# The spill of a staging buffer of ranks, issued one write earlier on ACT

## The chip, the cores and the metric

The kernel runs on one core of a Trainium2 chip. TensorE (PE) multiplies, VectorE (DVE) and ScalarE (ACT) work on tiles in on-chip memory, SyncE (SP) and ACT issue the large transfers. The metric is device time in microseconds (us), lower is better.

## The reference, cut to what matters

```python
# layer 0: e from x; then
h = adj @ (adj.T @ e)                   # adj is 5120 x 5120, float32
x = layernorm(x + layernorm(h) * gamma + beta + x)
# layer 1
mask = (adj != 0)
rank = jnp.cumsum(mask, axis=1)
k = jnp.minimum(rank[:, -1:], 100.0)
pos = rank - (rank[:, -1:] - k)
w = mask * jnp.where(pos > 0, 0.5 ** (k - pos), 0.0)
x = layernorm(x + w @ (x @ weight) + bias)
```

Each nonzero of `adj` gets a weight that is a power of two by its place in its row, counted from the end. The weights depend on `adj` alone, so the kernel makes them while it streams `adj` for the first layer, keeps them as single bytes, and multiplies by them at the end.

## The kernel before

`adj` is read from memory twice, in tiles of 128 x 2560 float32 (1280 KB). The first pass computes adj.T @ e and makes the weights of one part of the columns by scans along rows. The second pass reads the tiles by chunks of 512 columns, ten chunks of eight tiles each, through a ring of four buffers (`adj`): SP issues the load of a tile when PE is done with the tile four before it (`tiles_used`).

The first four chunks of the second pass (`FULL`) are the **ranked stretch**: there the weights have still to be made. Two chunks are worked at once, a pair of 16 tiles, and there are two pairs. The stretch is cut into 160 **slots**, each for one block of 128 x 512 of `adj`, five to a tile. For each slot

- DVE has made the mask of the tile (line 1058, one instruction for five slots) from the landed tile;
- PE adds to a running count in one of two PSUM banks (lines 673 and 678) and releases ACT (`ranks_made`), then does its four products with `t` for the slot (line 653);
- ACT writes the bank as bytes into a staging buffer (line 848) and releases PE (`ranks_out`). PE's count for a slot waits until ACT has written the slot two before it, since they share a bank.

Ten slots, or two tiles, are a **group** (`GROUP`), so there are 16 groups, 0 to 15, of which each fills one of two staging buffers in turn. The buffers are called by the tensors that they lie in: even groups fill `hi_mid`, odd groups `stage`. When a group is full, ACT issues a **spill** of 640 KB from the buffer to memory, `w_spill` (line 829). The first write of a group waits, besides for its count, until the spill from the same buffer, that of two groups before, has landed (`spilled`); groups 0 and 1 wait for other transfers or none. The order on ACT is that of its code: an instruction that waits holds all behind it. The spill itself waits until all ten writes of its group are done (`ranks_out` against `GROUP * (n + 1)`).

After group 7 (between the pairs) and after group 15 ACT also copies two finished sums out of PSUM (`copy_h`, line 823), and in the second pair it takes four short square roots for the layer norm (line 805). Between the pairs PE turns two blocks (line 598). After the stretch come six chunks without ranks (about 428 to 585 us of the span), mixed with the first units of the final product, and then the rest of that product, for which SP loads the spilled bytes back once all spills have landed.

Of the kernel before, what the change touches and what calls it, by code (L numbers as in the profile page):

```python
# [37 lines left out]
UNITS = BLOCKS // UNIT  # L38
# [32 lines left out]
RANKS = UNIT  # L71
# [4 lines left out]
GROUP = 2 * UNIT  # L76
# [8 lines left out]
FULL = CHUNKS - RANKED  # L85
# [71 lines left out]
def adjacency_layers(  # L157
# [7 lines left out]
    with ctx:  # L165
# [57 lines left out]
        def bank(b, n=1):  # L223
            return psum[:, b * CHUNK:(b + n) * CHUNK]
# [520 lines left out]
        def _(act):  # L745
# [11 lines left out]
            def spill_row(m):  # L757

                act.wait_ge(row_bytes, TURNS * (m + 1))
                nc.scalar.dma_start(row_flat[m // 2 - SPILL_ROW, m % 2, :, :], row_stages[m % 4].bitcast(F32))\  # L760
                    .then_inc(row_spilled[m % 4], 16)

            def write_row_byte(body, i, n, row=None, last_tile=False):
                m, half = 2 * SCANNED * body + i, i % 2
                act.wait_ge(rows_turned, TURNS * m + n + 1)
                at = half * TURNS + n
                if row is not None:
                    to = w_bytes[:, bass.ds(row * (BLOCKS * P) + at * CHUNK, CHUNK)]
                else:
                    to = row_stages[m % 4][:, n * CHUNK:(n + 1) * CHUNK]  # L770
                    if n == 0 and m >= 2 * SPILL_ROW + 4:

                        act.wait_ge(row_spilled[m % 4], 16 * ((m - 2 * SPILL_ROW) // 4))
                nc.scalar.activation(to, bank(turn_bank(i, n, last_tile)), ACT.Relu, bias=odd[:, int(SINGLE[half]):int(SINGLE[half]) + 1])\  # L774
                    .then_inc(row_bytes, 1)
                if row is None and n == 0 and m > 2 * SPILL_ROW:
                    spill_row(m - 1)
# [24 lines left out]
            def std(n, steps, of_step, made):  # L802

                act.wait_ge(of_step, steps)
                nc.scalar.activation(rstd[:, n, :], sums[:, n, :], ACT.Sqrt, bias=eps[:, :], scale=1.0 / D)\
                    .then_inc(made, 1)
# [11 lines left out]
            def copy_h(s):  # L818

                act.wait_ge(tiles_used, A_TILES + (s + 1 if s >= FULL else s // 2 * 2 + 2) * UNITS)  # L820
                if s >= 2:
                    act.wait_ge(h_turned, s - 1)
                nc.scalar.activation(hT[:, side(s)], h_of(s), ACT.Copy).then_inc(hT_copied, 1)

            def spill(n):

                act.wait_ge(ranks_out, GROUP * (n + 1))
                pair, g, place = n // UNITS, n % UNITS, (n + 1) % len(stages)
                nc.scalar.dma_start(w_spill[pair, g, :, :, :].rearrange("p c x -> p (c x)"),
                                    stages[place].rearrange("p c x -> p (c x)").bitcast(F32))\  # L830
                    .then_inc(spilled[place], 16)

            def pair_b(pair):
                for k in range(PAIR_SLOTS):
                    at = PAIR_SLOTS * pair + k
                    n, place = at // GROUP, (at // GROUP + 1) % len(stages)
                    if at % GROUP == 0:
                        if n == 1:

                            for stage_spilled in row_spilled[0:2]:  # L840
                                act.wait_ge(stage_spilled, 16 * 2 * (ROWS - SPILL_ROW) // 4)
                        if n >= 2:

                            act.wait_ge(spilled[place], 16 * (n // 2))

                    act.wait_ge(ranks_made, at + 1)
                    b = k % GROUP // 2
                    nc.scalar.activation(stages[place][:, k % 2, b * CHUNK:(b + 1) * CHUNK], bank(k % 2), ACT.Relu)\  # L848
                        .then_inc(ranks_out, 1)
                    if at < TURNS:  # L850
                        write_row_byte(BODIES - 1, 5, at, last_tile=True)
                    if at == TURNS:
                        spill_row(SCAN_TILES - 1)
                    if at % GROUP == 0 and n:
                        spill(n - 1)
                    for c in range(2):
                        if pair and k == UNIT * (2 + 6 * c) + UNIT - 1:
                            std(0, (2 * pair - 2 + c) * NORM_STEPS + 5, norm_step, std_made)
                        if pair and k == UNIT * (4 + 6 * c) + UNIT - 1:
                            std(1, (2 * pair - 2 + c) * NORM_STEPS + 14, norm_step, std_made)  # L860
# [18 lines left out]

            for pair in range(FULL // 2):  # L880
                pair_b(pair)
                if pair == FULL // 2 - 1:
                    spill(FULL * RANKS * UNITS // GROUP - 1)
                for c in range(2):
                    copy_h(2 * pair + c)

# [311 lines left out]
```

## Time and profile before

| | us |
|---|---|
| median of three runs | 690.37 |
| the three runs | 684.92, 690.37, 690.44 |
| the profiled execution, its time | 686.32 |
| its span | 684.4 |

| engine | busy us | share of the span |
|---|---|---|
| PE | 657.8 | 96% |
| DVE | 462.6 | 68% |
| ACT | 369.1 | 54% |

The span runs from the first to the last instruction of the execution that was profiled; its time is 1.9 us longer. All times in the rows are counted from the start of the span. The ranked stretch lies at about 283 to 428 us. TensorE's granted clock is full (1.00) in it. The names `Wn.i` below stand for the write of slot i of group n by ACT: `W3.0` is the first write of group 3, `W2.9` the tenth and last of group 2.

### The profile page before, as it was taken

The numbers are of one execution on the slowest core, as the hardware profiler recorded it, in microseconds if no ns is written. First come the engines' busy times: TensorE is split into PE (matmuls) and PEld (weight loads), VectorE is DVE, ScalarE is ACT, GpSimd is POOL, SyncE is SP. The second block draws the span as 40 slices with busy tenths as digits, with TensorE's granted clock in tenths as the row PEclk, the third lists the DMA queues.
The fourth block names the chain that finished last, engine by engine and source line by source line (L and its number), as shares of the span: only waits on it lengthen the run. The fifth ranks groups of instructions, "written<-read, shape, count | busy, mean of one in ns | idle before, by whom it ended". The sixth has DMA issues, their size and how long they took to land.

```text
span 684.4 us, 17581 instructions
## 1 busy us (share of the span) xinstructions
PE 657.8 (96%) x7432; PEld 380.1 (56%) x7432; DVE 462.6 (68%) x493; ACT 369.1 (54%) x516; POOL 25.3 (4%) x59
## 2 busy tenths in 40 slices
PE   8999999999999998799898998999999999999995
PEld 5555555554555555576555555566666666565552
DVE  5999999999999997323335562755515516668884
ACT  2465656665656556766566666331411412577773
POOL 2101000010101000000000000000000000000000
PEclk9999999999999999999999999999999999999998
DMA  9999999999999999599999999999999998735401
GB/s 362 423 424 410 420 420 405 423 397 429 392 426 387 425 403 425 204 363 365 336 346 359 342 363 329 415 399 379 406 414 409 404 395 349 283 121 208 159 1 77
DMA packets 32689, 239.51 MB, mean 350 GB/s; under 512 B 3328, under 2 KB 3712, under 8 KB 11904
## 3 DMA queue, kind: packets, MB, share of 16 engines
q1 hardware_dynamic: 29040, 225.59, 83.5%
q10 hardware_dynamic: 3600, 13.20, 4.7%
q8 instruction: 40, 0.66, 0.4%
q14 instruction: 9, 0.07, 0.0%
HBM read 224.35 MB, written 14.42 MB: 349 GB/s over the span
## 4 chain that ended last, share of the span: by engine, by line
PE 77%; DMA 13%; DVE 5%; ACT 2%; issue 2%; POOL 0%; ACTq 0%; DVEq 0%; POOLq 0%; SPq 0%
PE psum L514 22%; PE psum L653 19%; PE psum L628 17%; DMA w_spill<-hi_mid 8%; PE psum L546 7%; PE psum L543 4%; PE psum L673 3%; PE psum L678 3%; DMA w_spill<-stage 3%; DMA adj<-adj_cols 2%; DMA adj<-adj_rows 2%; DVE halves L936 1%; DVE halves L948 1%; PE psum L482 1%; PE psum L606 1%
## 5 line engine op out<-in xcount | busy, mean ns | idle before, releaser
L653 PE MATMUL psum<-adj,t 128*64 128x256 f32 x1600 | 206.4, 379 | 0.5 <-DMA adj<-adj_cols 0.5
L774 ACT ACTIVATE w_bytes<-psum,odd 128x512 f32 (+1 forms) x200 | 129.7, 685 | 88.6 <-PE psum L546 86.9
L514 PE MATMUL psum<-adj,e_now 128*64 128x512 f32 x640 | 169.8, 594 | 0.9 <-DMA adj<-adj_rows 0.8
L653 PEld LDWEIGHTS psum<-adj,t 128*64 128x64 f32 x1600 | 114.3, 137 | 60.8 <-DMA adj<-adj_cols 1.0
L948 DVE TENSOR_TENSOR_SCAN halves<-halves 128x1280 bf16<-128x1280 bf16 x48 | 137.0, 2854 | 1.7
L1058 DVE TENSOR_SCALAR halves<-adj 128x2560 bf16<-128x2560 f32 x32 | 47.6, 1493 | 81.5 <-DMA adj<-adj_cols 61.3
L628 PE MATMUL psum<-halves,hi_mid 128*64 128x512 bf16 x800 | 100.2, 380 | 1.4 <-DVE halves L1050 1.2
L673 PE MATMUL psum<-halves,rest_w 128*64 128x512 bf16 x312 | 60.9, 380 | 9.2 <-ACT hi_mid L848 7.1
L543 PEld LDWEIGHTS psum<-minus_ident,halves 128*64 128x64 bf16 x960 | 56.8, 110 | 22.5 <-issue 19.6
L546 PEld LDWEIGHTS psum<-big_ident,halves 128*64 128x64 bf16 x960 | 55.5, 110 | 23.7 <-issue 23.1
L628 PEld LDWEIGHTS psum<-halves,hi_mid 128*64 128x64 bf16 x800 | 44.9, 110 | 37.5 <-issue 2.7
L543 PE MATMUL psum<-minus_ident,halves 128*64 128x128 bf16 x960 | 64.6, 219 | 0.4 <-DVE halves L948 0.4
L546 PE MATMUL psum<-big_ident,halves 128*64 128x128 bf16 x960 | 64.7, 219 | 0.0
L848 ACT ACTIVATE hi_mid<-psum 128x512 uint8<-128x512 f32 x80 | 47.2, 596 | 30.4 <-PE psum L678 19.4
L678 PE MATMUL psum<-halves,rank_w 128*64 128x512 bf16 x320 | 62.3, 379 | 0.0
L546 PEld LDWEIGHTS psum<-minus_ident,halves 128*64 128x64 bf16 x960 | 37.4, 110 | 42.9 <-issue 33.0
L848 ACT ACTIVATE stage<-psum 128x512 uint8<-128x512 f32 x80 | 47.5, 597 | 22.1 <-PE psum L678 20.8
L628 PE MATMUL psum<-halves,low 128*64 128x512 bf16 (+1 forms) x480 | 56.8, 344 | 0.0
L936 DVE TENSOR_SCALAR halves<-adj 128x2560 bf16<-128x2560 f32 x32 | 47.4, 1480 | 13.8 <-PE psum L546 13.8
L1013 DVE COPY norm<-psum 128x256 f32<-128x256 f32 x10 | 4.2, 423 | 77.3 <-PE psum L598 77.3
L514 PEld LDWEIGHTS psum<-adj,e_now 128*64 128x64 f32 x640 | 40.4, 137 | 26.4 <-issue 24.6
L816 ACT ACTIVATE halves<-adj 128x2560 uint16<-128x2560 uint8 x21 | 48.9, 2329 | 2.9 <-PE psum L628 1.5
(89 smaller groups left out, 581.2 us busy)
## 6 DMA issues: line engine op xcount, KB each, us to landing
adj<-adj_cols SPq DMA_DIRECT2D x80, 1280.0 KB, 8.6
adj<-adj_rows SPq DMA_DIRECT2D x64, 1280.0 KB, 9.8
t<-adj_rows SPq DMA_DIRECT2D x16, 1280.0 KB, 9.9
adj<-w_spill SPq DMA_DIRECT2D x8, 1280.0 KB, 5.9
w_spill<-hi_mid ACTq DMA_DIRECT2D x8, 640.0 KB, 10.0
w_spill<-stage ACTq DMA_DIRECT2D x8, 640.0 KB, 8.6
adj<-row_spill SPq DMA_DIRECT2D x2, 1280.0 KB, 7.3
w_bytes<-x_cols SPq DMA_DIRECT2D x1, 1280.0 KB, 6.1
```

Source lines behind the costliest of these rows:

```text
L514: last = nc.tensor.matmul(bank(c // 2)[low_row:low_row + D, :], e_now[:, r, :], a_slot(j % A_RING)[:, k * CHUNK:(k + 1) * CHUNK], start=fi ...
L543: nc.tensor.matmul(to[lo:hi, :], halves[:, SCAN_0 + cols:SCAN_0 + cols + D], minus_ident[:, :], start=True, stop=False)
L546: last = nc.tensor.matmul(to[lo:hi, :], two[:, upper, cols:cols + D], (minus_ident if SINGLE[half] else big_ident)[:, :], start=SINGLE[hal ...
L628: last = nc.tensor.matmul(out_bank[upper * D:(upper + 1) * D, c0:c1], third(part, b), weights_of(place, b, c0, c1, resident), start=first ...
L653: last = nc.tensor.matmul(h_of(s)[upper * D:(upper + 1) * D, :], t[:, block, :], adj[:, tile % RING, at + c0:at + c1], start=block == 0, s ...
L673: nc.tensor.matmul(bank(c)[lo:hi, :], rest_w[:, lo:hi], slot((tile + 3) % RING)[:, i * CHUNK:(i + 1) * CHUNK], start=False, stop=False, sk ...
L678: last = nc.tensor.matmul(bank(c)[lo:hi, :], rank_w[:, lo:hi], slot((tile + 3) % RING)[:, i * CHUNK:(i + 1) * CHUNK], start=False, stop=Tr ...
L774: nc.scalar.activation(to, bank(turn_bank(i, n, last_tile)), ACT.Relu, bias=odd[:, int(SINGLE[half]):int(SINGLE[half]) + 1])\
L816: nc.scalar.activation(weights_to(u), bytes_of(u), ACT.Copy, scale=128.0).then_inc(w_by_act, 1)
L848: nc.scalar.activation(stages[place][:, k % 2, b * CHUNK:(b + 1) * CHUNK], bank(k % 2), ACT.Relu)\
L936: nc.vector.tensor_scalar(two[:, :, cols].rearrange("p two (b k) -> p b two k", k=D), a_slot(j % A_RING).rearrange(by_two, two=2, k=D), 0. ...
L948: scanned = nc.vector.tensor_tensor_scan(scan, odds, evens, start, ALU.add, ALU.add)
```

## The change

ACT issues the spill of group n right behind the group's tenth write Wn.9, where before it came behind the first write of the next group, W(n+1).0. The last spill, that of group 15, stood behind its tenth write already, by a line of its own after the loop; that line goes. The number of instructions, their waits and sizes stay the same, and those of PE, DVE, SP and POOL stand in the same order.

```diff
                     if at == TURNS:
                         spill_row(SCAN_TILES - 1)
-                    if at % GROUP == 0 and n:
-                        spill(n - 1)
+                    if at % GROUP == GROUP - 1:
+                        spill(n)
...
             for pair in range(FULL // 2):
                 pair_b(pair)
-                if pair == FULL // 2 - 1:
-                    spill(FULL * RANKS * UNITS // GROUP - 1)
                 for c in range(2):
                     copy_h(2 * pair + c)
```

On ACT, in groups 4 and 5 of the stretch, this stood before. `ranks_made` is PE's release, `spilled0` and `spilled1` are the landings of the spills of the two buffers, `ranks_out` counts ACT's own finished writes:

```order
L848 ACTIVATE hi_mid<-psum 128x512 [waits ranks_made,spilled1]
L829 DMA w_spill<-stage 128x1280 [waits ranks_out]
L848 ACTIVATE hi_mid<-psum 128x512 [waits ranks_made] x9
L848 ACTIVATE stage<-psum 128x512 [waits ranks_made,spilled0]
L829 DMA w_spill<-hi_mid 128x1280 [waits ranks_out]
```

And at the same place after the change:

```order
L829 DMA w_spill<-stage 128x1280 [waits ranks_out]
L848 ACTIVATE hi_mid<-psum 128x512 [waits ranks_made,spilled1]
L848 ACTIVATE hi_mid<-psum 128x512 [waits ranks_made] x9
L829 DMA w_spill<-hi_mid 128x1280 [waits ranks_out]
L848 ACTIVATE stage<-psum 128x512 [waits ranks_made,spilled0]
```

The spill has moved ahead of the one write that waits for the other buffer's spill.

Between the pairs, groups 7 and 8 on ACT, before:

```order
L848 ACTIVATE stage<-psum 128x512 [waits ranks_made] x9
L823 ACTIVATE hT<-psum 128x256 [waits tiles_used] x2
L848 ACTIVATE hi_mid<-psum 128x512 [waits ranks_made,spilled1]
L829 DMA w_spill<-stage 128x1280 [waits ranks_out]
L848 ACTIVATE hi_mid<-psum 128x512 [waits ranks_made] x9
```

and after:

```order
L848 ACTIVATE stage<-psum 128x512 [waits ranks_made] x9
L829 DMA w_spill<-stage 128x1280 [waits ranks_out]
L823 ACTIVATE hT<-psum 128x256 [waits tiles_used] x2
L848 ACTIVATE hi_mid<-psum 128x512 [waits ranks_made,spilled1]
L848 ACTIVATE hi_mid<-psum 128x512 [waits ranks_made] x9
```

Here the spill has also moved ahead of the two copies.

## Rows read from the trace of the kernel before

**Rows 1.** The page's chain that ended last, by engine

```profile
PE 77%; DMA 13%; DVE 5%; ACT 2%; issue 2%; POOL 0%; ACTq 0%; DVEq 0%; POOLq 0%; SPq 0%
```

**Rows 2.** Waits, 283 to 428 us: engine, line, waited for, us in total, times, longest

```profile
DVE halves L1058 <- DMA adj<-adj_cols: 61.3, 24, 5.9
...
ACT hi_mid L848 <- DMA w_spill<-hi_mid: 10.9, 5, 2.8
...
ACT stage L848 <- DMA w_spill<-stage: 1.1, 2, 0.6
```

**Rows 3.** Timeline of ACT, groups 0 and 1: start, us, what, idle before

```profile
288.76 0.60 ACT L848 ACTIVATE hi_mid<-psum 128x512 uint8<-128x512 f32 x1 [0.27 <-PE psum L678]
289.71 0.60 ACT L848 ACTIVATE stage<-psum 128x512 uint8<-128x512 f32 x1 [0.35 <-PE psum L678]
289.74 0.33 ACTq L829 DMA_DIRECT2D w_spill<-hi_mid  x1
290.49 0.60 ACT L848 ACTIVATE stage<-psum 128x512 uint8<-128x512 f32 x1 [0.18 <-PE psum L678]
...
297.40 0.60 ACT L848 ACTIVATE stage<-psum 128x512 uint8<-128x512 f32 x1 [0.27 <-PE psum L678]
```

**Rows 4.** Timeline of ACT, the end of group 5 and the start of group 6

```profile
333.21 0.60 ACT L848 ACTIVATE stage<-psum 128x512 uint8<-128x512 f32 x1 [0.27 <-PE psum L678]
336.47 0.60 ACT L848 ACTIVATE hi_mid<-psum 128x512 uint8<-128x512 f32 x1 [2.65 <-DMA w_spill<-hi_mid]
336.47 0.33 ACTq L829 DMA_DIRECT2D w_spill<-stage  x1
...
337.78 0.60 ACT L848 ACTIVATE hi_mid<-psum 128x512 uint8<-128x512 f32 x1 [0.23 <-PE psum L678]
```

**Rows 5.** Chain in order of time, four spills of groups on time or nearly: start, us

```profile
298.35 8.91 DMA w_spill<-stage
307.28 9.92 DMA w_spill<-hi_mid
...
325.59 10.85 DMA w_spill<-hi_mid
...
344.77 9.81 DMA w_spill<-hi_mid
```

**Rows 6.** Line 829, 383 to 400 us (spills 383.1, 391.7), then 420 to 429 (420.2, 428.5)

```profile
DMA to landing us min/median/max: 8.3/8.8/9.4
...
DMA to landing us min/median/max: 10.1/10.5/10.9
```

**Rows 7.** Timeline, all engines, the end of group 15

```profile
427.87 0.60 ACT L848 ACTIVATE stage<-psum 128x512 uint8<-128x512 f32 x1 [0.27 <-PE psum L678]
...
428.44 0.33 SPq L348 DMA_DIRECT2D adj<-adj_cols  x1
428.50 0.34 ACTq L829 DMA_DIRECT2D w_spill<-stage  x1
428.94 0.38 ACT L823 ACTIVATE hT<-psum 128x256 f32<-128x256 f32 x1 [0.48 <-ACT stage L848]
```

**Rows 8.** Line 829, 289 to 428.6 us: all 16 spills, issue to landing

```profile
DMA to landing us min/median/max: 7.4/9.6/10.9
```

**Rows 9.** Windows: stretch, us, busy of five engines, clock, DMA share, GB/s

```profile
253.00:270.00 17.00, 15.81 (x214) 9.22 (x212) 13.23 (x8) 8.51 (x14) 0.00 (x0) 1.00 1.01 424
283.00:428.00 145.00, 135.81 (x1245) 82.33 (x1246) 62.61 (x72) 93.27 (x163) 0.00 (x0) 1.00 0.96 344
...
307.00:345.00 38.00, 35.13 (x326) 21.31 (x323) 13.30 (x9) 23.82 (x41) 0.00 (x0) 1.00 0.96 356
```

**Rows 10.** Line 348, 283 to 428 us: the 31 loads of tiles, issue to landing

```profile
DMA to landing us min/median/max: 6.0/8.9/10.2
```

**Rows 11.** Timeline of ACT, group 8, a slot after PE turned two blocks

```profile
359.22 0.60 ACT L848 ACTIVATE hi_mid<-psum 128x512 uint8<-128x512 f32 x1 [0.97 <-PE psum L678]
```

**Rows 12.** Timeline of DVE, a mask that starts as its tile lands

```profile
354.64 1.49 DVE L1058 TENSOR_SCALAR halves<-adj 128x2560 bf16<-128x2560 f32 x1 [3.30 <-DMA adj<-adj_cols]
```

## Prediction

> **What bounds the kernel now.** I read the page's chain first. It is PE for 77% of the span, and DMA holds 13% [rows 1], more than DVE and ACT together. Then I read the waits of the ranked stretch. DVE waits longest, for loads, but PE never waits for a mask there, so that idle time is room. What counts is ACT waiting for spills to land, 10.9 + 1.1 us in 7 waits [rows 2], because PE's counts wait for ACT's writes in turn. How much of it reaches PE is taken from the rhythm.
>
> The rhythm is in the timeline of ACT. Undisturbed, a slot takes 0.863 us (from 290.49 to 297.40 there are 8 slots in 6.91 us) [rows 3], so a group takes 8.63 us. From the tenth write of group 0 (288.76 [rows 3]) to that of group 15 (427.87 [rows 7]) there are 150 slots, 139.11 us, where the rhythm alone needs 129.45. The difference is 9.66. Of it PE's turning between the pairs takes 0.70 (0.97 of idle time where 0.27 is usual, [rows 11] against [rows 3]). **So 9.0 us are lost, 1.3% of the span, and that is all that the change can give back at this place.**
>
> How one loss arises is seen at group 6 [rows 4]. W5.9 starts at 333.21. W6.0 waits for the spill of group 4, issued at 325.59, 10.85 us on its way [rows 5], and starts at 336.47, 3.26 us behind W5.9. The third write of the group comes at 337.78, where the rhythm would have put it at 333.21 + 3 x 0.863 = 335.80. So 1.98 us are lost, and a first write may come 3.26 - 1.98 = 1.28 us behind the tenth one before it without harm: PE has the other bank to fill meanwhile.
>
> **The change part by part.** It moves 15 of 16 issues, and each issue is one instruction of 0.33 us [rows 3].
>
> *When a spill goes out.* Before, it went out 0.02 us behind the start of the next first write, which is 0.95 to 0.98 us behind the start of the tenth write when nothing is late [rows 3], and 3.26 when it is [rows 4]. After, it stands where the last spill stands today, which was issued at 428.50, 0.63 us behind the start of its tenth write [rows 7] (0.60 of writing, 0.03 until the issue). It no longer waits behind a first write that is itself held by the other buffer.
>
> *The room that a spill has.* A spill of group n must be down when W(n+2).0 is due, at most 8.63 + 1.28 = 9.91 us behind Wn.9. Before, the room was 9.91 - 0.97 = 8.94 us. After, it is 9.91 - 0.63 = 9.28 us, plus what PE lost at W(n+1).0, because that loss moves the due time and no longer moves the issue. In short: loss(n+2) = landing(n) - 9.28 - loss(n+1), and nothing where that is negative. Applied to group 6 as it was, the room before gives 10.85 - 8.94 = 1.91 for the 1.98 seen.
>
> *What the issue costs on ACT.* Behind the last spill ACT's next instruction starts at 428.94, 0.47 us behind the end of the write [rows 7]. So an undisturbed first write will start 0.60 + 0.47 = 1.07 us behind the tenth instead of 0.95. That is under the 1.28 that is free, so I put it at nothing. If that cover were gone, it would be 0.12 us times 15, 1.8 us. Queued behind the issue are, besides that write, only the two copies between the pairs, which PE needs five slots later; they cost nothing.
>
> *How long a spill is on its way.* This is the unknown. The landings range from 7.4 to 10.9 us, with a median of 9.6 [rows 8]. After the change every spill is issued at the moment at which a tile ends, beside the load that SP issues then (428.44 and 428.50 [rows 7]), also where the group was late. The rows nearest to that are the spills that went out on time or nearly before, within a slot of a tile's end: 8.91, 9.92, 10.85, 9.81 [rows 5], 8.3, 9.4, 10.1 [rows 6]. The spills that were held back with their first write (such as 336.47 [rows 4]) went out well behind a tile's end, and are left aside. I take the seven in their order and run them through the formula: losses of 0, 0.64, 0.93 (10.85 - 9.28 - 0.64), 0, 0, 0.12, 0.70, which is 2.4 us in seven groups. For the 14 groups that wait, 2 to 15, that is 4.8 us. **The gain is 9.0 - 4.8 = 4.2 us.**
>
> The bounds: landings of 9.28 or less give no loss at all and the whole 9.0 back. At the other end stands the one spill that was issued just as all will be, 10.9 us [rows 6]; with it in every group, losses of 1.6 alternate with none, 7 x 1.6 = 11.2 us, so 2.2 us worse than now. I stay with the seven, because that spill met the loads of the next stretch, which come faster than in the ranked one.
>
> *What the room in the loads covers.* A load is issued when the tile four before it is done, and its mask must be ready three tiles later, 12.95 us; the mask takes 1.49 [rows 12], so a load has 11.46 us. The longest took 10.2 [rows 10]. A load beside a spill can grow by 1.3 us before PE waits. So the loads cost nothing in the sum. With 15 groups a little faster the next stretch starts earlier by the same amount and runs as it did.
>
> *The sum.* Against the profiled execution: a span of 684.4 - 4.2 = 680.2, and a time of 686.3 - 4.2 = 682.1. The median of the runs shown is 4.1 us above that execution, two of three runs at 690.4 and one at 684.9. I state the prediction against the median: 690.4 - 4.2 = **686.2**. The measurement of this kernel can tell about 1%, 6.9 us, from no change.
>
> **The rivals.**
>
> *All stalls go (18%).* For it: half of the undisturbed landings are near or below 9.4. If the spill, by starting earlier and steadily, lands within 9.28, the time is 690.4 - 9.0 = 681.4. Against it: in neighbouring groups the landings grew, 8.91 then 9.92 [rows 5], 8.3 then 9.4 [rows 6], which looks like a queue that fills.
>
> *The transfers are the limit (20%).* The DMA engines are shown busy 96% of the stretch, at 344 GB/s, and at 356 in its quickest long part [rows 9]. The rhythm alone would ask for two tiles and a spill, 2 x 1.311 + 0.655 = 3.28 MB, in 8.63 us, 380 GB/s. If loads with stores cannot pass 356, 15 groups take 49.2 MB / 0.356 = 138.1 us, and only 1.0 us of 139.1 can be had: 689.4. The stalls would then come back as longer landings. Against it: 424 GB/s at 253 to 270 us, where loads and smaller stores run together [rows 9].
> The Trainium skill, "DMA: Bandwidth & Descriptors", section "Where 436 GB/s comes from", says that for transfers between memory and SBUF the memory side, about 358 GB/s a core, is what binds. By that rule, an estimate, the gain would be 139.1 - 49.2 / 0.358 = 1.7 us; the 424 GB/s of this trace disagree with it, and the measurement decides.
>
> *Spill and load issued together slow the spill (16%), the case on the other side.* If every spill takes the 10.9 us of the last one, the loss is 11.2 where it was 9.0, and the time is 692.6. The point from which this decides is 7 x (landing - 9.28) = 9.0, a landing of 10.6 us. For it: it was seen twice, 10.85 and 10.9 [rows 5, 6]. Against it: 8.3 and 8.91 under nearly the same conditions.
> The Trainium skill, "DMA: Bandwidth & Descriptors", section "Issuing engines are not separate DMA queues", says that transfers started by ACT and by SP run on the same 16 DMA engines and interleave. By that rule the spill would share with the load from its first byte, which is the mechanism of this rival; no row here shows the two apart.
>
> *The issue comes no earlier (4%).* If ACT held the spill until more than its own writes was done, all would stay: 690.4. The spill of group 15 speaks against it.
>
> **How the numbers follow.** My forecast has 42%: a gain of 4.2, with its own range from steady landings of 9.6 (losses of 0.32 seven times, 2.2 us, gain 6.8: 683.6) to 10.4 (1.12 seven times, 7.8, gain 1.2: 689.2). The range that should hold the time 8 times in 10 reaches from just beyond the whole 9.0 (680.8) to the case of steady 10.9 (692.6). Faster by over 1% needs nearly all stalls gone: 0.20. Slower by over 1% needs 9.0 + 6.9 = 15.9 us of losses, landings of 9.28 + 15.9 / 7 = 11.6, longer than any in the rows: 0.05. Within 1%: 0.75.
>
> **What would show it.** In the changed kernel's timeline each spill should be issued 0.63 us behind the start of the tenth write, also in groups before a late one, and within 0.1 us of a load. First writes that are not held should start 1.07 us behind the tenth. The waits of ACT for spills should fall from 12.0 us to about 5 to 7, late groups should mostly alternate with punctual ones, and 150 slots should take about 135 us instead of 139.1. PE should still wait for no mask. The prediction is wrong if the median landing leaves 9.2 to 10.4, if the GB/s of the stretch do not rise from 344 to about 354, or if PE starts to wait for loads at the start of the next stretch, near 428 to 440 us.

## The result, and the profile after

The changed kernel takes 677.87 us (median of four runs, 676.73 to 679.57), the kernel before 688.85 (four runs, 684.92 to 690.44). The ratio is 0.9855, with a 95% interval of 0.9821 to 0.9889: 10 to 11 us faster, where 4.2 were forecast and 680.8 was the lower end of the range. All ratios are of fast runs, which leaves out runs more than 1.5% above the fastest of their kernel (one in the row "before again" of the table below, three in "early but coupled").

The profiled execution has a span of 676.1 us and a time of 678.0. The page's chain that ended last, by engine:

```profile
PE 85%; DMA 5%; DVE 4%; ACT 3%; issue 1%; ACTq 0%; DVEq 0%
```

DMA fell from 13% [rows 1] to 5%, and PE took its place. The waits of 283 to 425 us (columns as in [rows 2]):

```profile
DVE halves L1056 <- DMA adj<-adj_cols: 60.0, 25, 6.1
...
ACT stage L848 <- DMA w_spill<-stage: 5.1, 4, 1.7
...
PE psum L673 <- ACT stage L848: 2.0, 3, 0.8
```

ACT waited 12.0 us for spills in 7 waits [rows 2], and now 5.1 us in 4. DVE's wait for loads is as it was, and PE still waits for no mask.

The timeline of ACT at the first issue:

```profile
287.31 0.60 ACT L848 ACTIVATE hi_mid<-psum 128x512 uint8<-128x512 f32 x1 [0.27 <-PE psum L678]
287.94 0.33 ACTq L829 DMA_DIRECT2D w_spill<-hi_mid  x1
288.39 1.24 ACT L848 ACTIVATE stage<-psum 128x512 uint8<-128x512 f32 x2 [0.49 <-PE psum L678]
```

The spill leaves 0.63 us behind the start of the tenth write, and the next group's first write starts 1.08 behind it, both as worked out ahead. One of the three groups that are still held by much, group 11, and the end of group 15:

```profile
374.64 0.60 ACT L848 ACTIVATE hi_mid<-psum 128x512 uint8<-128x512 f32 x1 [0.27 <-PE psum L678]
375.26 0.33 ACTq L829 DMA_DIRECT2D w_spill<-hi_mid  x1
376.80 1.09 ACT L848 ACTIVATE stage<-psum 128x512 uint8<-128x512 f32 x2 [1.56 <-DMA w_spill<-stage]
378.11 0.60 ACT L848 ACTIVATE stage<-psum 128x512 uint8<-128x512 f32 x1 [0.23 <-PE psum L678]
...
420.33 0.60 ACT L848 ACTIVATE stage<-psum 128x512 uint8<-128x512 f32 x1 [0.27 <-PE psum L678]
```

Here the difference from [rows 4] is plain: the spill at 375.26 goes out although the write behind it is held until 376.80. Line 829 in this kernel, all 16 spills, and then the chain's DMA pieces in the stretch:

```profile
DMA to landing us min/median/max: 7.5/8.7/10.2
```

```profile
366.63 10.14 DMA w_spill<-stage
384.78 10.24 DMA w_spill<-stage
403.03 9.92 DMA w_spill<-stage
```

From the tenth write of group 0 to that of group 15 it is 420.33 - 287.31 = 133.02 us, where it was 139.11 [rows 3, 7]. Less 129.45 for the rhythm and 0.70 for PE's turning, 2.9 us are lost in place of 9.0. So of the 8.3 us between the two profiled spans 6.1 come from the ranked stretch. Another 1.45 lie ahead of the first tenth write (287.31 for 288.76), where nothing was changed, and 0.7 behind the last one (255.8 us to the end for 256.5). The other two traces of the kernel before have 255.8 there as well, so the 0.7 is not the change's.

The stretch moved more bytes in the same time (windows, columns as in [rows 9]):

```profile
283.00:422.00 139.00, 136.76 (x1258) 88.04 (x1260) 61.30 (x72) 93.98 (x164) 0.00 (x0) 1.00 0.97 365
```

### The profile page after: what moved, and what is told of

Same layout as the page of the kernel before. It is cut to its first block, busy times and chain, and to the rows that moved or that the text cites. A ratio compares the mean times of both kernels' runs of the same rounds, so it can differ in the third digit from the quotient of the medians.

```text
span 676.1 us, 17581 instructions
## 1 busy us (share of the span) xinstructions
PE 656.2 (97%) x7432; PEld 387.0 (57%) x7432; DVE 462.7 (68%) x493; ACT 369.3 (55%) x516; POOL 25.0 (4%) x59
## 4 chain that ended last, share of the span: by engine, by line
PE 85%; DMA 5%; DVE 4%; ACT 3%; issue 1%; ACTq 0%; DVEq 0%
PE psum L514 23%; PE psum L653 23%; PE psum L628 18%; PE psum L546 8%; DMA w_spill<-stage 4%; PE psum L673 4%; PE psum L678 4%; PE psum L543 4%; DMA low<-small 1%; DVE halves L946 1%; PE psum L606 1%; DVE halves L934 1%; DVE halves L1048 1%; ACT stage L848 1%; ACT w_bytes L774 1%
## 5 line engine op out<-in xcount | busy, mean ns | idle before, releaser
L653 PEld LDWEIGHTS psum<-adj,t 128*64 128x64 f32 x1600 | 116.3, 137 | 58.1 <-issue 0.5
L543 PEld LDWEIGHTS psum<-minus_ident,halves 128*64 128x64 bf16 x960 | 58.0, 110 | 21.8 <-issue 17.6
L546 PEld LDWEIGHTS psum<-minus_ident,halves 128*64 128x64 bf16 x960 | 37.9, 110 | 42.4 <-issue 31.7
```

The source lines that it names most:

```text
L543: nc.tensor.matmul(to[lo:hi, :], halves[:, SCAN_0 + cols:SCAN_0 + cols + D], minus_ident[:, :], start=True, stop=False)
L546: last = nc.tensor.matmul(to[lo:hi, :], two[:, upper, cols:cols + D], (minus_ident if SINGLE[half] else big_ident)[:, :], start=SINGLE[hal ...
L653: last = nc.tensor.matmul(h_of(s)[upper * D:(upper + 1) * D, :], t[:, block, :], adj[:, tile % RING, at + c0:at + c1], start=block == 0, s ...
```

## The experiments

In what follows the **stretch** is the time from the start of the tenth write of group 0 to that of group 15, 150 slots, read from the timeline of ACT, and the **loss** is the stretch less 129.45 and 0.70. Ratios are to the kernel before on the same chip.

| kernel | median us | ratio (95% interval) | stretch | loss | median landing |
|---|---|---|---|---|---|
| before, first trace | 688.85 | | 139.1 | 9.0 | 9.6 |
| before again | 689.49 | 0.9995 (0.9965 to 1.0026) | 138.4 | 8.2 | 9.1 |
| before, third trace | (one run, 689.48) | | 145.2 | 15.0 | 9.4 |
| changed, first trace | 677.87 | 0.9855 (0.9821 to 0.9889) | 133.0 | 2.9 | 8.7 |
| changed again | 678.86 | 0.9840 (0.9806 to 0.9874) | 131.6 | 1.4 | 8.6 |
| changed, third trace | 677.05 | 0.9819 (0.9783 to 0.9854) | 132.2 | 2.0 | 9.2 |
| uncoupled | 679.54 | 0.9865 (0.9830 to 0.9901) | 132.7 | 2.6 | 9.2 |
| early but coupled | 685.44 | 0.9913 (0.9873 to 0.9953) | 137.4 | 7.2 | 8.4 |
| one write later | 697.45 | 1.0136 (1.0083 to 1.0190) | 154.5 | 24.3 | 8.9 |
| half the bytes | 679.79 | 0.9885 (0.9849 to 0.9922) | 133.4 | 3.2 | 8.5 |
| spill in two parts | 702.01 | 1.0221 (1.0161 to 1.0281) | 154.3 | 24.1 | 9.5 |
| load behind the spill | 676.64 | 0.9837 (0.9788 to 0.9886) | 130.9 | 0.7 | 7.8 |
| the same again | 676.92 | 0.9825 (0.9789 to 0.9861) | 130.5 | 0.3 | 7.8 |
| issued by POOL | 689.15 | 0.9990 (0.9958 to 1.0022) | 146.8 | 16.7 | 10.0 |

### The changed kernel and the kernel before, once more

> The changed kernel again, for a second trace and more runs. All theories: faster than before by 8 to 11 us; 150 slots of the ranked stretch in 132 to 134 us; landings of the spills 8 to 9.3 us in the first pair, up to 10.3 in the second.

> The kernel before again, as a null comparison and a second trace. Expected: ratio 1.000 within 0.4%; 150 slots in 138 to 142 us; landings from 7.4 to 11 us. If its losses in the stretch vary by some us between traces, the spread of the times of before (684.9 to 690.4) comes from there.

The time of the changed kernel came as expected. Its stretch of 131.6 us was a little shorter than stated, and its landings, 7.4 to 9.8 us, reached 9.7 in the first pair already. The kernel before came as expected too and lost 8.2 us in an execution of 683.7 us. Its waits in the stretch, again in many groups:

```profile
ACT stage L848 <- DMA w_spill<-stage: 10.6, 7, 2.9
...
ACT hi_mid L848 <- DMA w_spill<-hi_mid: 5.1, 4, 2.0
```

The 23 further runs of the kernel before, taken beside these, spread from 684.2 to 693.7, all 15 runs of the changed kernel from 675.9 to 679.6. A spread of nearly 10 us in one kernel and of under 4 in the other asked for a trace of a slower execution.

> One more trace of the kernel before. If the spread of its times (684 to 694 us) is made in the ranked stretch, then its time less its losses there stays at 675 to 678 us, as in the two traces so far (686.3 with 8.9 lost, 683.7 with 8.2 lost); a slower execution shows 10 us or more lost.

The time was 689.48. The tenth writes of group 0 and of group 15:

```profile
286.63 0.60 ACT L848 ACTIVATE hi_mid<-psum 128x512 uint8<-128x512 f32 x1 [0.27 <-PE psum L678]
...
431.79 0.60 ACT L848 ACTIVATE stage<-psum 128x512 uint8<-128x512 f32 x1 [0.27 <-PE psum L678]
```

Its chain in order of time, four spills in a row:

```profile
296.21 9.06 DMA w_spill<-stage
305.30 9.77 DMA w_spill<-hi_mid
315.10 9.26 DMA w_spill<-stage
324.39 12.96 DMA w_spill<-hi_mid
```

Each starts when the one before it has landed: 296.21 + 9.06 = 305.27, 305.30 + 9.77 = 315.07, and so on. That is the coupling in plain sight: for these groups the period is not 8.63 us but one landing. The last of them took 12.96 us, and the timeline of ACT shows what it cost:

```profile
331.74 0.60 ACT L848 ACTIVATE stage<-psum 128x512 uint8<-128x512 f32 x1 [0.27 <-PE psum L678]
337.37 0.60 ACT L848 ACTIVATE hi_mid<-psum 128x512 uint8<-128x512 f32 x1 [5.04 <-DMA w_spill<-hi_mid]
337.38 0.33 ACTq L829 DMA_DIRECT2D w_spill<-stage  x1
337.87 0.59 ACT L848 ACTIVATE hi_mid<-psum 128x512 uint8<-128x512 f32 x1
339.13 0.60 ACT L848 ACTIVATE hi_mid<-psum 128x512 uint8<-128x512 f32 x1 [0.67 <-PE psum L678]
```

The whole stretch lost 15.0 us there. Time less loss is 686.3 - 9.0 = 677.3, 683.7 - 8.2 = 675.5 and 689.5 - 15.0 = 674.5 for the three traces of before (675 to 678 were expected), and 675.1, 677.8 and 677.5 for the three of the changed kernel. Over all fourteen traces of the table it lies between 674.5 and 678.8, while the loss goes from 0.3 to 24.3. So what differs from kernel to kernel is made in this stretch, and so is, in these three traces, what sets the slower execution of the kernel before apart.

### Uncoupled, but not earlier

```diff
                     if at % GROUP == 0:
+                        if n:
+                            act.wait_ge(ranks_made, at + 1)
+                            spill(n - 1)
...
-                    if at % GROUP == 0 and n:
-                        spill(n - 1)
```

> The spill is issued where an undisturbed one went out before (0.95 us behind the start of the tenth write, once PE has released the next slot), but ahead of the wait for the other buffer's spill: the coupling is gone, the 0.3 us are not gained, and the first write of each group comes 0.1 us too late (1.6 us in all). Theory A (a held first write delayed the next spill, that coupling was the loss, and landings are short once issues are steady, about 8.6 us): stretch of 134 to 136 us, 4 to 6 us faster than before. Theory B (the moment of the issue beside the load makes landings short, and 0.4 us later they are 9.6 us as before): landings stay at 9.3 to 9.8, stretch 137 to 138.5 us, 1 to 2 us faster than before.

The timeline of ACT at group 3:

```profile
314.20 0.60 ACT L851 ACTIVATE stage<-psum 128x512 uint8<-128x512 f32 x1 [0.27 <-PE psum L678]
315.06 0.33 ACTq L829 DMA_DIRECT2D w_spill<-stage  x1
315.86 1.08 ACT L851 ACTIVATE hi_mid<-psum 128x512 uint8<-128x512 f32 x2 [1.06 <-DMA w_spill<-hi_mid]
```

The issue comes 0.86 us behind the tenth write, 0.09 sooner than the undisturbed one before, and is not held although the write behind it is. The stretch took 132.7 us and the time fell by 1.35%: nearly all of the gain with only 0.09 of the 0.32 us by which the changed kernel issues sooner. The gain, 9 us, is well above the 4 to 6 of theory A (stretch of 134 to 136). Theory B's 137 to 138.5 is refuted, though the median landing, 9.2 us, came near its 9.3 to 9.8. The second trace of the kernel before is the fair comparison: a median landing of 9.1 us cost 8.2 us there, and one of 9.2 costs 2.6 here. So it is not that landings must be short; they only must not be added up.

### Early, but coupled

```diff
                     if at % GROUP == GROUP - 1:
+                        if n:
+                            act.wait_ge(spilled[n % len(stages)], 16 * ((n + 1) // 2))
                         spill(n)
```

> The spill is issued right behind the tenth write, as in the changed kernel, but waits in addition for the landing of the other buffer's spill, so that the old coupling is kept and only the 0.3 us and the meeting with the load are new. Theory A (coupling): held groups come back, stretch 136 to 138 us, at most 3 us faster than before. Theory B (moment beside the load): landings 8 to 9.3 us, which never reach the next tenth write, so nothing is held and the stretch takes 132 to 134 us, as in the changed kernel.

The stretch took 137.4 us, with the shortest median landing of all kernels at that place, 8.4. In the first pair no group was held and the kernel ran like the changed one. Then two spills took 9.5 and 11.0 us, and six of the last eight groups were held, as here in ACT's timeline:

```profile
410.43 0.33 ACTq L829 DMA_DIRECT2D w_spill<-stage  x1
410.86 1.08 ACT L848 ACTIVATE hi_mid<-psum 128x512 uint8<-128x512 f32 x2 [2.27 <-DMA w_spill<-hi_mid]
```

Its 12 runs lie between 676.1 and 690.1 us, and two of them (676.1 and 679.0) are about as fast as the changed kernel, presumably because they met no long landing; no trace shows such a run. How much it gains depends on what is compared: the median of all 12 runs is 3.2 us below that of the kernel before beside it (688.68), the ratio of 0.9913, without the three longest runs, stands for 6 us. Either way it is more than theory A's "at most 3 us" and well under the gain of the changed kernel; the stretch is in theory A's range, and theory B's 132 to 134 us is refuted. With the uncoupled kernel this settles the division: the decoupling alone gives nearly all, the 0.3 us alone a third to a half of it, and the two overlap. That the 0.3 us help by making the first held group rarer fits the trace, but was not shown apart.

### One write later

```diff
-                    if at % GROUP == 0 and n:
+                    if at % GROUP == 1 and n:
                         spill(n - 1)
```

> The kernel before with each spill one more write later, behind the second write of the next group. The issue comes about 1.8 us behind the start of the tenth write and still follows a first write that may be held. Coupling theory: the room shrinks from 8.94 to 9.91 - 1.8 = 8.1 us, so that with landings of 8.0 to 9.5 us nearly every group is held: losses of 0.3 to 1 us in 14 groups, a stretch of 140 to 145 us, 2 to 6 us slower than before. Theory that the place beside the load sets the landings: issued 1.2 us behind the load they are 7.5 to 8.3, the losses stay near 9, same time as before within 2 us.

The time rose by 1.4%, and the stretch to 154.5 us, well above the 140 to 145 of the coupling theory; "same time as before" is refuted. The chain in order of time has these pieces:

```profile
317.63 10.09 DMA w_spill<-stage
327.75 9.15 DMA w_spill<-hi_mid
336.94 12.77 DMA w_spill<-stage
```

The landings at 1.2 us behind a load were not 7.5 to 8.3 us but 7.4 to 13.1. The loss grows more steeply than the room shrinks: the issue of an undisturbed spill comes 1.73 us behind the tenth write where it came 0.95 behind it, and these 0.8 us less room cost 15 us of stretch against the first trace. By the third writes of the groups 19.3 of the 24.3 us are lost; the other 5.0 are lost in later slots, in which the granted clock was low (0.51 at 351.6 to 355.6 us). That is taken up further down.

### Half the bytes

```diff
-                nc.scalar.dma_start(w_spill[pair, g, :, :, :].rearrange("p c x -> p (c x)"),
-                                    stages[place].rearrange("p c x -> p (c x)").bitcast(F32))\
+                nc.scalar.dma_start(w_spill[pair, g, :, 0, :], stages[place][:, 0, :].bitcast(F32))\
```

> The kernel before, with only the first of the two chunks of a group spilled, 320 KB for 640 (the final product reads these bytes for both chunks, so its values are not the reference's; its work is the same). Places, waits and coupling stay as before. If a landing beyond the room is what is lost, landings of 6.5 to 8 us lie under 8.94 everywhere, no first write is held, the stretch takes 130 to 131 us, and the time is 8 to 11 us less than before. If PE's loss had another cause than the spill's landing, it stays at 8 us.

The time fell by 1.15%, in the range given, with the issue in its old coupled place. But the stretch was 133.4, not 130 to 131: in the second pair there are still landings over 8.94 us, although the first pair has none until its end. Two spills of 320 KB, issued at 369.0 and at 378.6 us, took

```profile
DMA to landing us min/median/max: 9.6/9.6/9.6
...
DMA to landing us min/median/max: 9.1/9.1/9.1
```

So what was lost is indeed a landing beyond its room, and a landing is not mainly made of the spill's own bytes. The smaller spills also leave the loads more room; the two effects are not apart here.

### The spill in two parts

```diff
+                    if at % GROUP == 5:
+                        spill(n, 0, 3)
                     if at % GROUP == GROUP - 1:
-                        spill(n)
+                        spill(n, 3, UNIT)
```

> The changed kernel with each spill in two: three fifths behind the sixth write of the group, two fifths behind the tenth. The last part is 256 KB and should land in 6.5 to 8 us, so nothing is held: stretch of 130.2 to 131 us, 1.5 to 3 us faster than the changed kernel, 10 to 13 faster than before. Rival: the pieces are shorter in memory (1536 and 1024 bytes) and cost more time of the DMA engines, and ACT issues 16 more; then loads and spills take longer and the time is that of the changed kernel or 1 to 3 us more.

This is the largest miss. The rival was right in kind and far too small: the time is 2.2% above before. Both parts together count for the next write of a buffer, and ACT waited up to 8.0 us at once:

```profile
ACT stage L848 <- DMA w_spill<-stage: 18.7, 3, 8.0
```

Line 829 in this kernel (31 issues within 287 to 443.5 us):

```profile
DMA to landing us min/median/max: 6.2/9.5/23.0
```

A transfer of 256 or 384 KB in pieces of 1 and 1.5 KB had a median of 9.5 us and a longest landing of 23.0; that one is the last spill, which holds no write, and the longest of the others took 16.9. Whether the short pieces or the doubled number of transfers is to blame was not tried apart.

### The load 0.3 us behind the spill

```diff
-            with sp.Fori(1, CHUNKS * UNITS // RING) as turn:
+            for freed in range(FULL * UNITS):
+                sp.wait_ge(tiles_used, A_TILES + freed + 1)
+                if freed % 2 and freed < FULL * UNITS - 1:
+                    sp.wait_ge(ranks_made, UNIT * (freed + 1) + 1)
+                load_tile(cols_flat, (freed + RING) * TILE, freed % RING)
+            with sp.Fori(1 + FULL * UNITS // RING, CHUNKS * UNITS // RING) as turn:
```

> The changed kernel, but SP issues the load that would go out beside a spill about 0.3 us behind it (once PE has the next count ready); all else stays. Coupling theory: it makes no difference, stretch 131.5 to 133.5 us, the time of the changed kernel within 1.5 us. Theory that the order of spill and load sets the landing: spills land 0.5 us or more sooner (mean below 8.2 for 8.6 to 8.8), no group is held, stretch 130.2 to 131 us.

> The changed kernel on the same chip as the next run, for a direct comparison. Expected by all: 677 to 679.5 us, stretch of 131.5 to 133.5 us, one held group in four, each behind a landing of more than 9.28 us.

> The kernel with the load 0.3 us behind the spill again, beside the changed kernel. If the shorter landings of the first look (mean 7.3 us) come from the order, they come again: mean below 7.9, stretch at most 131.3 us, 0.5 to 2 us faster than the changed kernel. If they were chance, mean 8.4 to 8.9 and the same time within 0.5 us.

The timeline of all engines of its second trace shows the order, the spill 0.27 us ahead of the load:

```profile
306.30 0.33 ACTq L834 DMA_DIRECT2D w_spill<-hi_mid  x1
...
306.57 0.33 SPq L348 DMA_DIRECT2D adj<-adj_cols  x1
```

Landings of this kernel, and of the changed kernel beside it on the same chip:

```profile
DMA to landing us min/median/max: 3.8/7.8/9.6
```

```profile
DMA to landing us min/median/max: 7.6/9.2/9.8
```

The landings are shorter both times (means of 7.3 and 7.7 us, for 8.6 to 9.2 in the three traces of the changed kernel), and the stretch, 130.9 and 130.5 us, is all but free of loss. So sending the load behind the spill does shorten the landing, as the rival had it. Whether the order does it, or that the load leaves 0.34 us later, is not apart. The gain of 0.5 to 2 us in time did not come: the medians are 676.92 and 677.05 us, and 1.7 us less in the stretch is not more than the runs of either spread (675.7 to 678.8 and 675.9 to 679.5). It is at best the equal of the changed kernel in what these runs can tell. For the changed kernel the expectation held: four of 14 groups lost time (0.14 to 0.55 us each), all behind a landing of more than 9.28 us.

### The spills issued by POOL

```diff
+            for n in range(FULL * RANKS * UNITS // GROUP):
+                pair, g, place = n // UNITS, n % UNITS, (n + 1) % len(stages)
+                pool.wait_ge(ranks_out, GROUP * (n + 1))
+                nc.gpsimd.dma_start(w_spill[pair, g, :, :, :].rearrange("p c x -> p (c x)"),
...
-                    if at % GROUP == GROUP - 1:
-                        spill(n)
```

> The changed kernel with the spills issued by POOL, which has nothing else to do there, behind the same tenth write. Coupling theory: POOL holds no write and is held by none, ACT's first writes come 0.92 us behind the tenth instead of 1.07, and what is left is the landing: if POOL's path is no slower than ACT's, stretch of 131 to 133 us, the time of the changed kernel within 1.5 us. Rival: POOL writes its descriptors in software, so that the transfer starts 1 us or more later and a landing of 9.5 to 10.5 us holds every second group: stretch 134 to 138 us, 2 to 6 us slower than the changed kernel.

The edit has one part more, which the lines above leave out: before the second pair DVE waits for earlier spills of rows (no idle time of DVE in the stretch ends with them). POOL's instruction took 0.53 to 1.77 us, which counts into the landing, and the landings of the 16 spills were

```profile
DMA to landing us min/median/max: 8.1/10.0/11.8
```

The stretch took 146.8 us, above even the rival's 134 to 138, and the time is that of the kernel before. Nothing is coupled here, so this is the case of long landings alone: with a median of 10.0 us where the room is 9.91 - 0.89 = 9.02, decoupling alone leaves 16.7 us of loss, 12.1 of them by the third writes of seven groups.

## Why the prediction was wrong

**The place and the mechanism were right.** Group 11 of the first trace is the formula at work: a landing of 10.14 less the room of 9.28 gives 0.86, and the third write came at 378.11 - 374.64 - 3 x 0.863 = 0.88 us late. For the landings of 10.24 and 9.92 behind it the formula gives 0.96 and 0.64, and the timeline 0.98 and 0.66. The issue at 0.63 and the first write at 1.07 us were right as well, and so was that the issue on ACT costs nothing. Held groups alternated with punctual ones in the second pair. The same formula gives the four losses of the third trace within 0.03 us.

**The step that failed is the first sum: "So 9.0 us are lost, 1.3% of the span, and that is all that the change can give back at this place."** It is true of one execution. The prediction noted that this execution lay 4.1 us under the median of the runs, and then took the median as its base and the 9.0 us as the loss that belongs to it. Both could not hold. The third trace of before, at 689.5 us, near the median, lost 15.0. So, as far as three traces can tell, what lies between the profiled execution and the median is itself loss of the same kind, and the change took it away too. Counted from the profiled execution, the forecast was 682.1, and 678.0 was measured.

An estimate from the traces divides the miss of 686.2 - 677.9 = 8.3 us. Time less loss averages 675.8 us in the three traces of before, so its median of 688.85 holds about 13.1 us of loss, 4.1 more than the 9.0. The landings, next paragraph, make 4.8 - 2.1 = 2.7 us. The last 1.5 are the base: the median of three runs was 690.37, with the fourth it is 688.85, and 688.7 to 689.5 in the later rounds.

**The landings were mis-sized.** The seven values from the kernel before gave 4.8 us of loss. The changed kernel's three traces lost 2.9, 1.4 and 2.0 us, 2.1 on average, with median landings of 8.7, 8.6 and 9.2 for the 9.6 that the seven average. The prediction had named a median outside 9.2 to 10.4 as a sign of being wrong, and the first trace gave it. An eighth spill that went out on time was left out of the seven, the one at 289.74 [rows 3], which landed after 8.0 us. The growth from group to group that was read as "a queue that fills" is gone in the first pair of the first trace. One possible reason, not shown, is that the held spills themselves had gone out at changing moments beside the loads. That the moment beside the load matters is shown by the load-behind kernel; how much of the shortening comes from it in the changed kernel is not separated, since the landings of the uncoupled kernel were 9.2 us and those of the third trace of the changed one too.

**The rivals.** "All stalls go" was nearest, with a time of 681.4, and had 18%. The transfers were not the limit: 365 GB/s at 283 to 422 us, above the 356 on which that rival stood. The rule of the Trainium skill that stood beside it ("DMA: Bandwidth & Descriptors", section "Where 436 GB/s comes from", about 358 GB/s a core) is not borne out by that row either. Spill and load issued together did not slow the spill to 10.9 us. The range was too narrow at its fast end, because it ended at the loss of one execution, and 0.20 for "faster by over 1%" was too little for the same reason.

## What to carry to other kernels

Where a transfer out of a double buffer is issued behind an instruction that waits for the other buffer, two landings are chained, and one long landing delays all that follow; move the issue ahead of that wait even if it is issued hardly earlier. It pays while most landings fit the room; the spills issued by POOL, with 10.0 us in a room of 9.0, gained nothing over the kernel before. A chain of DMA pieces in which each starts as the one before it ends is how the profile shows it. Before a loss is read from one profiled execution, set its time beside the median and the spread of the runs: a kernel whose runs spread by ten microseconds may lose more in the stretch at hand than its trace shows, and that spread is part of what a change can give.

## What the runs showed of the hardware that was not expected

**A long wait of PE is paid twice.** In the third trace of before PE stood idle for most of 332 to 338 us. These are the windows around it (columns as in [rows 9]):

```profile
332.00:338.00 6.00, 1.85 (x18) 0.86 (x14) 1.49 (x1) 0.96 (x3) 0.00 (x0) 0.98 0.91 365
338.00:342.00 4.00, 3.98 (x24) 2.06 (x26) 1.88 (x2) 1.69 (x4) 0.00 (x0) 0.60 0.50 204
```

Behind it the mean granted clock is 0.60, so PE ran most of these 4 us at the lower of its two levels, 1.2 GHz. The writes of ACT show it:

```profile
339.13 0.60 ACT L848 ACTIVATE hi_mid<-psum 128x512 uint8<-128x512 f32 x1 [0.67 <-PE psum L678]
340.84 0.60 ACT L848 ACTIVATE hi_mid<-psum 128x512 uint8<-128x512 f32 x1 [1.11 <-PE psum L678]
```

One slot took 1.71 us instead of 0.86. The waits of 2 to 3 us in the first trace of before had no such effect (clock 1.00 in [rows 9]). This is part of why losses rise faster than landings: in the traces without such slots the losses at the third writes of the groups make up the whole loss (8.9 of 9.0 us in the first trace of before), while 5.0 of 24.3 us come on top with one write later and 4.6 of 16.7 with POOL.

**The landing of a store beside loads varies far more than its size explains.** In one kernel, with the same size, it ranged from 5.6 to 13.0 us (third trace of before), and halving the bytes moved the median only from about 9.4 to 8.5 us. The short landings have one thing in common: the spill went out long after the last load. The 5.6 is that of the spill at 337.38, 5.1 us behind a load, and four spills of the one-write-later kernel that went out more than 3 us behind one took 5.0 to 5.7 us. What makes single landings long was not settled.
